# Cross attention with an own step sequence per engine, and another common order of the stack's rows

### What does this kernel compute?

```python
x = x + tanh(g_xattn) * cross(layernorm(x), ctx_1024)      # x: 4 x 512 x 256, ctx: 4 x 64 x 256
x = x + tanh(g_ffn) * stack(layernorm(x))
...
# cross: 16 heads of 16
qk = einsum('bhqd,bhkd->bhqk', Q, K); scores = qk / sqrt(16)
feats = stack([scores.mean((-2, -1)), scores.max(-1).mean(-1), var(softmax(scores), -1, ddof=1).mean(-1)], -1)
hidden = gelu(linear(gelu(linear(feats, w1, b1)), w2, b2))
t = exp(clip(linear(hidden, w3, b3), log(0.1), log(10)))
out = linear(einsum('bhqk,bhkd->bhqd', softmax(qk / (2 * t)), V), Wo, bo)
...
# stack: 6 layers
for i in range(6):
    x = attn_layer(shift_tokens(x), ...) + x               # 16 heads of 64, local window of 64, rotary
    x = ffn_layer(shift_tokens(x), ...) + x                # gated, hidden size 682
```

### Which lines change?

The loop over j gets one more stage, and the body for each engine becomes a list of single steps that mixes up to five batches' steps. A finished batch (attended, output, its next layer norm) uses one bank, pj[2], in place of the two transpose banks, except for the last batch. The keys move to pj[1]. The mean of the scores comes from the sum of the queries over the tokens, which the activation that adds the bias accumulates, times the sum of the keys; the matmuls per tile that made it go. GpSimd's splits get another distribution among the scalings. In the stack, ORDER has the same steps in another sequence. Waits are added where the new sequences need them.

```diff
+    def on(b, step, *which):
+        if 0 <= b < B:
+            step(b, *which)
...
+    SPLITS = (6, 0, 3, 2, 0, 0, 3, 4, 1, 0, 0, 5, 0, 0, 2, 1, 9)
...
+        def back(b):
+            return (tr[0], tr[1]) if b == B - 1 else (pj[2], pj[2])
...
+            for n, more in enumerate(SPLITS):
+                for u in range(done, done + more):
                     split(u)
-                done += head
-                pool.wait_ge(t_ready.sem, t_ready.at(b, 1))
...
+                done += more
+                if n < B * TILES:
+                    by_temperature(n // TILES, n % TILES)
...
-            def score_means(b):
-                pe.wait_ge(q_ready.sem, q_ready.at(b, 2))
-                pe.wait_ge(ksum_ready.sem, ksum_ready.at(b, 1 + KC))
-                for t in range(TILES):
-                    for m in range(KC):
-                        o = 256 + (KC * t + m) * 8
-                        mm = pe.matmul(pj[2][:, o:o + 8], v.xqT[:, m, t * P:(t + 1) * P], v.ksbd[:, m, :], start=True, stop=True)
-                mm.then_inc(m_full.sem, 1)
...
+                for m in range(KC):
+                    pe.matmul(av[:, m * 8:m * 8 + 8], v.mean_w[:], ksbd[b % 2][:, m, :], start=True, stop=True)
...
+            def attended(b, m):
+                if m == 0:
+                    pe.wait_ge(atT_ready.sem, atT_ready.at(b, 2 * TILES))
+                    if 0 < b < B - 1:
+                        pe.wait_ge(nstd_ready.sem, nstd_ready.at(b - 1, 1))
+                elif b < B - 1:
+                    pe.wait_ge(o_ready.sem, o_ready.at(b, 1))
...
-            for j in range(B + 2):
-                A, S2, C = j < B, 0 <= j - 1 < B, 0 <= j - 2 < B
-                if A:
-                    queries(j)
-                if S2:
-                    features(j - 1)
-                if C:
-                    attended(j - 2)
...
+            for j in range(-1, B + 3):
+                on(j, scores, 0)
+                on(j + 1, mean)
+                on(j - 3, output, 0)
+                on(j + 1, keys)
+                on(j - 2, turned, 1)
+                on(j - 1, features)
+                on(j - 3, output, 1)
+                on(j - 1, hidden)
+                on(j - 1, temperature)
+                on(j, scores, 1)
+                on(j - 2, turned, 2)
+                on(j, values)
+                on(j + 1, variance)
+                on(j - 3, next_mean)
+                on(j - 2, turned, 3)
+                on(j, scores, 2)
+                on(j - 3, next_variance)
+                on(j - 2, attended, 0)
+                on(j - 1, turned, 0)
+                on(j, scores, 3)
+                on(j + 1, queries)
+                on(j - 2, attended, 1)
...
-                    act.activation(v.xqT[:, m, :], pj[m][:], ACT.Identity, bias=v.cols[:, m:m + 1]).then_inc(q_ready.sem, 1)
+                    act.activation(v.xqT[:, m, :], pj[m][:], ACT.Identity, bias=v.cols[:, m:m + 1],
+                                   accum_out=qsum[:, m:m + 1]).then_inc(q_ready.sem, 1)
...
+                    dve.tensor_scalar(ksbd[b % 2][:, m, :], v.bmask, v.ksum[:, m:m + 1], qsum[:, m:m + 1], ALU.mult, ALU.mult).then_inc(m_ready.sem, 1)
...
+            for j in range(-1, B + 3):
+                on(j, score_means)
+                on(j - 1, summed, 3)
+                on(j - 1, squares_summed, 3)
+                on(j, constants_ready)
+                on(j - 1, variances)
+                on(j - 3, updated, 0)
+                on(j, less_maximum, 0)
+                on(j - 1, hidden)
+                on(j + 1, centred)
...
-P10 D-12 T01 P11 T02 T03 A-10 D-13 A-11 O-10 T10 N10 S00 V-12
...
+S00 P10 P11 O-10 A-10 A-11 D00 V-12 V-13 E00 P12 O-11 P13 E01
...
```

More of the change, by code:

```diff
@@ L219, in cross_attention @@
         spare = own.enter_context(nc.sbuf_tensor("spare", [P, 2, 512], F32))
-        small = own.enter_context(nc.sbuf_tensor("features", [P, 2 * TILES * 3 * XH + 3 * TILES * XH], F32))
-        feats = [small[:, n * TILES * 3 * XH:(n + 1) * TILES * 3 * XH].rearrange("p (t f h) -> p t f h", t=TILES, f=3) for n in range(2)]
-        o = 2 * TILES * 3 * XH
+        small = own.enter_context(nc.sbuf_tensor("features", [P, 2 * TILES * 2 * XH + 3 * TILES * XH + KC], F32))
+        feats = [small[:, n * TILES * 2 * XH:(n + 1) * TILES * 2 * XH].rearrange("p (t f h) -> p t f h", t=TILES, f=2) for n in range(2)]
+        o = 2 * TILES * 2 * XH
         esum, e2sum, einv = [small[:, o + n * TILES * XH:o + (n + 1) * TILES * XH].rearrange("p (t h) -> p t h", t=TILES) for n in range(3)]
+        qsum = small[:, o + 3 * TILES * XH:o + 3 * TILES * XH + KC]
+        ksbd = [v.wx[:, o:o + KC * 8].rearrange("p (m h) -> p m h", m=KC) for o in (3668, 3552)]
         rsum = [v.wx[:, o:o + 3 * XH].rearrange("p (f h) -> p f h", f=3) for o in (3360, 3408)]
@@ L282, in _ @@
             done = 0
-            for b in range(B):
-                head = 8 if b == 0 else 2
-                for u in range(done, done + head):
+            for n, more in enumerate(SPLITS):
+                for u in range(done, done + more):
                     split(u)
-                done += head
-                pool.wait_ge(t_ready.sem, t_ready.at(b, 1))
-                for t in range(TILES):
[L290 to L298, removed]
+                done += more
+                if n < B * TILES:
+                    by_temperature(n // TILES, n % TILES)
             pool.wait_ge(o_full.sem, o_full.at(B - 1, 2))
@@ L304, in mean @@
             def mean(b):
+                if b > 0:
+                    pe.wait_ge(q_ready.sem, q_ready.at(b - 1, 1))
                 if b == 0:
@@ L392, in turned, with output @@
                 mm.then_inc(at_full.sem, 1)
[L394 to L407, removed]
+            def attended(b, m):
[5 more added lines that the diff above has]
+                    pe.wait_ge(o_ready.sem, o_ready.at(b, 1))
+                for r in range(4):
+                    mm = pe.matmul(back(b)[m][:], vbd[b % 2][:, 4 * m + r, :], v.atT[:, 4 * m + r, :], start=(r == 0), stop=(r == 3))
+                mm.then_inc(o_full.sem, 1)
+            def output(b, m):
+                if m == 0:
+                    pe.wait_ge(o_ready.sem, o_ready.at(b, 2))
+                elif b < B - 1:
+                    pe.wait_ge(y_step.sem, y_step.at(b, 1))
+                for k in range(KC):
+                    mm = pe.matmul(back(b)[m][:], v.xw[3][:, k, m * P:(m + 1) * P], v.xoT[:, k, :],
+                                   start=(k == 0), stop=(k == KC - 1))
+                mm.then_inc(y_full.sem, 1)
             def next_mean(b):
@@ L411, in next_mean @@
                 for k in range(KC):
-                    mm = pe.matmul(tr[0][:], v.mean_w[:], xrow(b, k), start=(k == 0), stop=(k == KC - 1))
+                    mm = pe.matmul(back(b)[0][:], v.mean_w[:], xrow(b, k), start=(k == 0), stop=(k == KC - 1))
                 mm.then_inc(nmean_ready.sem, 1)
@@ L417, in next_variance @@
                 for k in range(KC):
-                    mm = pe.matmul(tr[1][:], v.mean_w[:], sq2[:, k, :], start=(k == 0), stop=(k == KC - 1))
+                    mm = pe.matmul(back(b)[1][:], v.mean_w[:], sq2[:, k, :], start=(k == 0), stop=(k == KC - 1))
                 mm.then_inc(nvar_ready.sem, 1)
             pe.wait_ge(setup.sem, setup.at(0, 1))
-            mean(0)
-            keys(0)
-            variance(0)
-            for j in range(B + 2):
-                A, S2, C = j < B, 0 <= j - 1 < B, 0 <= j - 2 < B
-                if A:
-                    queries(j)
-                if S2:
-                    features(j - 1)
-                if C:
-                    attended(j - 2)
[L433 to L458, removed]
@@ L462, in squares @@
             def squares(b):
+                if b > 0:
+                    act.wait_ge(var_ready.sem, var_ready.at(b - 1, 1))
                 act.wait_ge(xc_ready.sem, xc_ready.at(b, 2))
@@ L466, in keys @@
             def keys(b):
+                if b == 0:
+                    loaded(act, next_in, following)
+                if b > 0:
+                    act.wait_ge(kbd_ready.sem, kbd_ready.at(b - 1, 2))
+                    act.wait_ge(ksum_ready.sem, ksum_ready.at(b - 1, 1))
                 act.wait_ge(k_full.sem, k_full.at(b, 1))
                 for m in range(KC):
-                    act.activation(v.xkT[:, m, :], pj[2][:, m * CTX:(m + 1) * CTX], ACT.Identity,
+                    act.activation(v.xkT[:, m, :], pj[1][:, m * CTX:(m + 1) * CTX], ACT.Identity,
                                    bias=v.cols[:, KC + m:KC + m + 1]).then_inc(k_ready.sem, 1)
             def deviation(b):
+                if b > 0:
+                    act.wait_ge(xn_ready.sem, xn_ready.at(b - 1, 1))
                 act.wait_ge(var_ready.sem, var_ready.at(b, 1))
@@ L504, in turned @@
             def turned(b, t):
+                if b > 0:
+                    act.wait_ge(o_full.sem, o_full.at(b - 1, 2))
                 act.wait_ge(at_full.sem, at_full.at(b, t + 1))
```

(197 more changed lines are left out.)

95 lines of the change are left out of this document (21 added, 74 removed).

### What does the profiler show before the change?

The page is one execution under the profiler, slowest core; times in us unless marked ns, Lnnn a source line. Parts: engine busy times, 40 slices in busy tenths (PEclk is TensorE's granted clock), DMA queues, the critical chain, the costliest instruction groups (busy, mean ns, idle before and its releaser), DMA issues. The chain is left out here.

```text
span 3203.0 us, 61371 instructions
## 1 busy us (share of the span) xinstructions
PE 3024.3 (94%) x22720; PEld 1926.7 (60%) x22720; DVE 1924.8 (60%) x3332; ACT 2015.2 (63%) x5497; POOL 1364.6 (43%) x1442
## 2 busy tenths in 40 slices
PE   5665789999999999999999999999999999999997
PEld 2332566666666666666666666666666666666663
DVE  4665576655666666566655656566566666666652
ACT  3332467667767767766766766766776776776670
POOL 4554354443444444344434444444343444444430
PEclk8776899999999999999999999999999999999998
DMA  6552100002010002010001010011000020100001
GB/s 228 211 188 81 47 2 1 1 3 80 1 41 1 1 3 80 2 41 1 3 10 71 1 41 1 3 41 40 10 32 2 3 80 1 41 1 1 1 2 53
DMA packets 33223, 116.49 MB, mean 36 GB/s; under 512 B 4196, under 2 KB 15648, under 8 KB 24736
## 3 DMA queue, kind: packets, MB, share of 16 engines
q1 hardware_dynamic: 31776, 110.47, 9.8%
q10 hardware_dynamic: 1152, 2.10, 0.2%
HBM read 76.90 MB, written 35.65 MB: 35 GB/s over the span
## 5 line engine op out<-in xcount | busy, mean ns | idle before, releaser
L1036 PE MATMUL pj<-wqkv,xs 128*128 128x512 f32 x3456 | 954.0, 417 | 16.1 <-POOL xs L993 16.1
L997 POOL TENSOR_TENSOR qk<-qk,rot_b 128x512 f32<-128x512 f32 x384 | 492.4, 1282 | 1047.0 <-DVE qk L1235 1040.9
L1036 PEld LDWEIGHTS pj<-wqkv,xs 128*128 128x128 f32 x3456 | 627.1, 190 | 205.3 <-issue 68.3
L1185 ACT ACTIVATE probs<-sc,nb,rn 128x128 f32<-128x128 f32 x1536 | 681.5, 461 | 34.7 <-DVE nb L1250 33.6
L1120 PE MATMUL pj<-xc,ffw 128*128 128x512 f32 x1056 | 498.7, 600 | 3.7 <-DVE xc L1278 3.7
L1152 ACT ACTIVATE sq<-pj 128x512 f32<-128x512 f32 x384 | 230.2, 599 | 372.0 <-PE pj L1036 372.0
L1009 POOL TENSOR_TENSOR probs<-probs,rs 128x512 f32<-128x512 f32 x384 | 398.7, 1044 | 107.4 <-DVE rs L1258 107.4
L1004 POOL TENSOR_TENSOR qk<-qk,rn 128x512 f32<-128x512 f32 x192 | 199.6, 1045 | 417.4 <-ACT rn L1169 417.4
L1232 DVE TENSOR_TENSOR rot_b<-pj,table 128x512 f32<-128x512 f32 x384 | 260.8, 679 | 168.9 <-ACT sq L1152 167.5
L1247 DVE TENSOR_REDUCE mx<-sc 128x8 f32<-128x1024 f32 x192 | 234.7, 1222 | 196.8 <-PE sc L1070 194.9
L1100 PE MATMUL pj<-oT,ffw 128*128 128x512 f32 x768 | 337.5, 592 | 0.8 <-DVE oT L1263 0.8
(11 more groups left out here) (157 smaller groups left out, 4274.8 us busy)
## 6 DMA issues: line engine op xcount, KB each, us to landing
parts<-wqkv SPq DMA_DIRECT2D x30, 1024.0 KB, 4.9
wqkv<-parts SPq DMA_DIRECT2D x30, 1024.0 KB, 5.6
ffw<-in_Wqkv SPq DMA_DIRECT2D x36, 512.0 KB, 5.8
ffw<-in_W SPq DMA_DIRECT2D x12, 704.0 KB
ffw<-in_Wo SPq DMA_DIRECT2D x6, 1024.0 KB
ffw<-in_W SPq DMA_DIRECT2D x6, 640.0 KB
kept<-x ACTq DMA_DIRECT2D x8, 256.0 KB, 4.0
oT<-kept SPq DMA_DIRECT2D x2, 1024.0 KB, 6.0
```

The lines of the kernel that those rows point to most:

```text
L997: pool.tensor_tensor(v.qk[:, c, :], v.qk[:, c, :], v.rot_b[:, c % 2, :], ALU.add).then_inc(sum_ready.sem, 1)
L1036: mm = pe.matmul(pj[slot][:], v.xs[:, t % 2, xp, k, :], v.wqkv[:, c, wp, k, :], start=(n == 0 and k == 0), stop=(n == 2 and k == KC - 1))
L1185: x = act.activation(v.probs[:, c % 2, n * P:(n + 1) * P], sc[:, e, pair * P:(pair + 1) * P], ACT.Exp, bias=v.nb[:, m, e, pair:pair + 1], ...
```

### What were the times without the change?

| | before |
|---|---|
| median of 3 runs | 3206.92 us (3206.13 to 3207.96) |
| the profiled execution, its span | 3204.82 us, 3203.0 us |
| TensorE busy, whole span | 3024.3 us (94%) |
| VectorE, ScalarE, GpSimd busy, whole span | 1924.8, 2015.2, 1364.6 us |
| VectorE busy in the first 300 us (sum of six stretches of 50 us) | 185.4 us |
| GpSimd busy in the same stretches | 161.3 us |
| TensorE's granted clock in these stretches, as a share of the full one | 0.84, 0.77, 0.78, 0.66, 0.82, 0.67 |
| matmuls from 250 to 300, 300 to 350, 350 to 400 us | 68, 92, 337 |

### Faster or slower?

Change in run time: -2.9%.

| | before | after |
|---|---|---|
| median | 3206.64 us | 3114.30 us (3110.03 to 3116.45, 4 runs) |
| ratio to before, 95% interval | | 0.971, 0.9693 to 0.9727 |
| the profiled execution, its span | 3204.82 us, 3203.0 us | 3110.03 us, 3108.2 us |
| first matmul of the stack at | 340.4 us | 265.7 us |
| from there to the end | 2862.6 us | 2842.5 us |

The kernel is 92 us faster (2.9%). The two profiled executions lie 95 us apart, and divide it so: 74.7 us in the cross attention, 20 us in the stack.

The account below looks back on a forecast made before the run. The prediction took VectorE's waits, with GpSimd's end as floor, to bound the cross attention, and a gapless TensorE the stack. 3207 less 48, plus some 8 us for waits, gave 3167 us, range 3130 to 3202.

Parts of the forecast that it names:

- the mechanism in the cross attention: Cross attention: the new sequences put previous batches' work into VectorE's gaps, most of them at the start of each round.
- the floor: Cross attention: GpSimd's work and temperature waits end near 290 us, so the gain can hardly exceed 60 us.
- the row order: Stack: the new common order removes no work on a gapless TensorE, so nothing, some 10 us either way.
- the 8 us added for new waits: Whole kernel: some 8 us added for waits that the fixed sequences meet on the chip.
- that term: Cross attention: of VectorE's 82 us of waits for scores, head features and tempered exponentials, 45 us are removable.
- 3 us for the small matmuls: Cross attention, TensorE: the score means' 64 small matmuls give back at most 7.9 us, partly on the path; 3 us counted.

### Why was the prediction wrong?

The forecast was 3167 us, in a range from 3130 to 3202; the kernel takes 3114.30. The direction and the mechanism in the cross attention were right; its gain was put too low, the floor that was set beside it was wrong, and the row order was given nothing. Between the two profiled executions the cross attention gained 74.7 us where 48 were forecast, the stack 20 where none was, and the 8 us added for new waits did not show.

The main cause of the outcome is the new order of the steps on the engines of the cross attention. With the old loops put back on all engines, the splits with them, and all else left new, the kernel took 3192.7 us: 78.4 of the 92 us. It acts as forecast, through VectorE's waits: up to the stack's first matmul VectorE was idle for 141.0 us before and is for 53.2 after, and from 100 to 200 us it is busy 98% of the time.

The step that failed first was the size of that term. It was put at 45 us, "a little over half" of VectorE's waits for scores, head features and tempered exponentials, 82 us in all, since filling and draining the pipeline were thought to keep theirs; with 3 us for the small matmuls that made 48. The trace shows 74.7 us: those three waits fell to about 4 us, and others too, so 88 us of idle time went, while VectorE's busy time grew by 13 us. Filling and draining do keep idle time (of the 53.2 us left, 23 lie in the first 50 us and 24 behind 200 us), but hardly any of it in these three waits; no row of the profile had supported the "half".

TensorE's clock rose with the new order, from 0.75 of the full one to 0.85 up to the stack, and the forecast did not name it. With the old loops alone put back it was 0.75 again, and nearly the same matmuls took 204.9 us in place of 183.9. So the faster TensorE is at most 21 us of the gain, by these two numbers; how much of that was on the path was not separated.

The second step that failed is the floor. GpSimd was said to end near 290 us, so that the cross attention could hardly gain more than 60 us. The work behind its last scaling was about right: the nine splits there took 39.8 us, and 35 to 40 were estimated. What was wrong is when that scaling comes. An end near 290 us puts it at 250 to 255; it ended at 219.1 us (285.7 before). Its waits for a temperature had been listed beside its work, and they were an effect of the same slow rounds: with shorter rounds the temperature comes earlier, all such waits fell from 89.9 to 40.3 us, and GpSimd's last split ended at 258.9 us. Nor does GpSimd set the length now: with the old distribution of its splits they ended at 232.4 us, and the kernel took 3115.0 us, no different.

The third is the row order, which was given nothing, since TensorE shows no gap in the stack and the order removes no work. With the old row order put back alone the kernel took 3133.7 us, so the order is worth 19.4 us, 0.8 us in each row. A row without a gap is not a row at its shortest: busy spans of neighbouring matmuls overlap, and which step follows which changes how far they are apart. Start to start, a single attended step (a part of the softmax times the values) holds TensorE for 0.61 us and two in a row for 1.08, and the new order has six such neighbours where the old one had three. With each kind's time taken from its start to the next kind's start, the attended steps account for 0.44 us of the 0.81 us a row. Of the rest, the first matmuls of the feed-forward layer give 0.60 us, the layer norm's variance takes 0.49 back and the softmax's transposes 0.13, and four other kinds give about a tenth each. Pairing alone is not enough, however: the old order with five more such pairs took 3137.6 us, since the moved steps made waits of half a microsecond elsewhere. So three more pairs without new waits fit about half of the gain; what brings the rest stays open.

The 8 us that were added for waits of the fixed sequences on the chip did not show. The 3 us for the score means were right in kind (64 matmuls of 7.9 us became 16 of 2.1 us), but their price is not visible: with the old loops put back, and the new bank for finished batches, the query sums, the keys' other bank and the added waits kept, the cross attention was 10 us longer than before (350.5 us to the stack's first matmul, against 340.4). With the new sequences, putting finished batches back into the two transpose banks costs 13 us (3127.5 us). The score means from query sums were not tried alone.

The one smaller change that was tried did not do it. With the old loops and only the first scores moved ahead of the other work on TensorE, the kernel took 3194.2 us, no less than without the move: VectorE's waits for features, temperature and scores summed to 69.2 us without it and to 69.0 us with it, only otherwise divided.

### What carries over to other kernels?

Where the busiest engine waits at the start of every round of a software pipeline, look for what else it could do then: here, moving the awaited step forward only moved the wait, and other batches' work filled it. A wait of an off-path engine is not part of its floor if it waits for the path that is being shortened; take its work and its transfers alone. And an engine with no gap in the profile can still differ in how long the same steps take in another order, so read start to start, not busy time.

### What did the runs show of the hardware?

VectorE's busy time up to the stack grew by 13 us with nearly the same work (259 instructions before, 255 after). The largest growth, 8.8 us, is in one group: the multiplication of the tempered tile, 16 instructions. The group before, and then after the change: busy, mean ns.

```profile
L673 DVE SCALAR_TENSOR_TENSOR v_odd<-v_odd,ffw 128x1024 f32<-128x1024 f32 x16 | 21.9, 1370 | 0.5
```

```profile
L701 DVE SCALAR_TENSOR_TENSOR v_odd<-v_odd,ffw 128x1024 f32<-128x1024 f32 x16 | 30.7, 1919 | 0.6
```

In order of time, GpSimd and VectorE of the changed kernel:

```profile
83.31 1.90 POOL L291 TENSOR_TENSOR oT<-oT,ffw 128x1024 f32<-128x1024 f32 x1
...
83.42 2.88 DVE L701 SCALAR_TENSOR_TENSOR v_odd<-v_odd,ffw 128x1024 f32<-128x1024 f32 x1
...
85.16 2.03 POOL L283 CAST wqkv<-ffw 128x1024 fp32r<-128x1024 f32 x1
...
86.22 1.21 DVE L642 TENSOR_REDUCE features<-sc 128x16 f32<-128x1024 f32 x1
...
89.65 1.04 POOL L283 CAST wqkv<-ffw 128x1024 fp32r<-128x1024 f32 x1
...
104.48 1.23 DVE L701 SCALAR_TENSOR_TENSOR v_odd<-v_odd,ffw 128x1024 f32<-128x1024 f32 x1
```

With GpSimd idle (at 104.48; it waits for 12.8 us up to 107.78) the instruction takes 1.23 us. Begun 0.11 us after one of GpSimd's, it takes 2.88 us, about the rest of that one and then its own 1.23; and GpSimd's next copy takes 2.03 us in place of the 1.04 at 89.65, about the rest of VectorE's and its own. A reduction, which has one input, stays at 1.21 us beside that copy. The page "SBUF — State Buffer" of the Trainium skill, section "Who interferes with whom", says that a VectorE instruction with two inputs in SBUF contends with a GpSimd instruction that reads SBUF, over a read port that they share, and that the share is an exclusive lock in which issue order decides who is blocked; the trace agrees with these numbers. In the changed kernel VectorE is busy 98% of the time from 100 to 200 us, so such a wait lengthens its work there; what the collisions cost in the kernel before, where VectorE stood idle for 141.0 us, was not measured.
